# Weighted values of both sequences in 16 products of 128 rows, a turn in four small products, and new orders of the first and last stage

### Which function is being tuned?

```python
x = x + _L0_attn_ref(_layernorm(x, axis=-1), ...)
x = x + _L0_xattn_ref(_layernorm(x, axis=-1), ctx_1024, ctx_1024, ...)
...
def _L0_xattn_ref(q, k, v, Wq, Wk, Wv, Wo):
...
    scores = jnp.einsum('bhqd,bhkd->bhqk', qh, kh) / np.sqrt(D_K).astype(np.float32)
    causal = jnp.tril(jnp.ones((S, S), dtype=bool))
    scores = jnp.where(causal, scores, -jnp.inf)
    attn = jax.nn.softmax(scores, axis=-1)
    out = jnp.einsum('bhqk,bhkd->bhqd', attn, vh)
    out = out.transpose(0, 2, 1, 3).reshape(B, S, D_MODEL)
    return out @ Wo.T
```

### What does the change do?

The values of both sequences now lie in a tile `V18` with 18 columns for each pair of heads, 9 of each sequence, and zeros where rows and columns belong to different sequences; so one product over 128 rows gives 18 columns, and a tile of tokens needs 16 of them, into one bank. ScalarE writes the values in two copies. The turn of the result is four products of 64x64 with the identity, which put each part into its place, and ScalarE copies it once instead of three times. The order strings of the first and the last stage are new, with SLOT and BEGIN; the last stage's work is the same.

```diff
--- before.py
+++ after.py
@@ -76,24 +76,24 @@
 
 
 AB_ORDER = {
-    "pe": "X1 q4 y6 v5 W3 a12 J1 V3 s4 b12 p05 a22 O3 b22 u5 a32 T1 o3 b32 w3 G1 a42 D1 b42 t5 p14 x3 Z2",
-    "act": "O5 a34 o5 T3 a44 e16 D3 C3 t7 x5 X2 Z4 p16 q5 W4 a13 j2 J2 e06 v6 p06 a23",
-    "dve": "e4 q4 t04 xn2 ag1 m07 b3 y8 ss3 be3 U5 R3 d14 t14 s16 Q3 s06 so5 d24 s25 K3 t24 ep1 m16 N5 r7 st0 "
-           "n7 d34 t34 w5 st25 ag25 ep25 xn25 m3 d44",
-    "pool": "u07 rn3 ro5 u16 pw25 l3 pw1",
+    "pe": "s5 O4 a23 u6 b23 T2 v5 t6 o4 X1 a33 w4 G2 b33 D2 y6 a43 x4 b43 q4 p15 Z3 a12 J1 W3 b12 p05 V3",
+    "act": "o4 T2 t6 a33 X1 e05 D2 C2 a43 x4 e15 q4 Z3 a12 j1 J1 p15 W3 p05 O3 a22 v4",
+    "dve": "ep1 d14 b3 be3 t14 R3 U5 st0 Q3 s16 K3 so5 s25 s06 r7 n7 d24 N5 t24 m06 m16 w5 st25 ag25 ep25 ag0 "
+           "d34 t34 xn25 m3 e3 t03 q3 xn1 y7 d44 ss2",
+    "pool": "l3 rn2 ro4 u05 pw24 u15 pw0",
 }
 
 DE_ORDER = {
-    "pe": "T2 oF6 oG6 hD5 hJ6 G3 s2 oH6 hK6 J1 oJ6 oI6 hL6 p02 hN6 hM6 ct3 om3 hA5 oK6 oL6 p12 av3 u2 hO6 X10 "
-          "hP6 oM6 t2 gT5 oN6 oA5 w2 oB5 b25 oO6 oP6 oC5 hE5 xc2 hF5 X34 oD5 hH5 hG5 g2 g34 oE5 hC4 hB4 hI5 cs2",
-    "act": "kG7 kH7 g14 x36 g24 hH7 h25 kB6 hC6 kI7 kC6 hB6 hI7 T3 hJ7 kJ7 kD6 hD6 e03 ex4 vc3 hK7 e13 kK7 p03 "
-           "sq2 kL7 hL7 hM7 kM7 ct4 hN7 kN7 em4 kA6 p13 hA6 kO7 hO7 kP7 t3 hP7 X11 ln2 gT6 lx2 kE6 hE6 kF6 xc3 "
-           "X35 hG6 hF6",
-    "dve": "qn3 xD7 ge4 h25 ab4 m36 su6 ls4 rc6 rg6 ti6 v15 id6 xE7 cf6 cs4 gj4 e06 xF7 xG7 v25 dm4 mx4 c03 "
-           "st10 c13 mm4 C4 xH7 f16 v2 a2 xI7 h45 xJ7 f26 md4 x5 gk6 gs6 xK7 gm6 gr6 st35 ss2 gg6 ag10 a04 a14 "
-           "xL7 r3 a24 n3 ag35 a34 a44 ep35 hh4 s14 xM7 ep10 n02 xN7 w3 st23 ag23 ep23 b26 xn23 xA6 xn35 xB6 "
-           "xO7 s24 xC6 xn10 xP7",
-    "pool": "v36 d25 m04 m14 bo4 h56 h66 pw24 pw36 pw11 gb4",
+    "pe": "oH6 oI6 hA5 hL6 X10 ct3 hM6 p12 oK6 hN6 p02 oL6 om3 av3 u2 hP6 oM6 t2 hO6 gT5 oA5 w2 oB5 oN6 b25 hE5 "
+          "oO6 hF5 xc2 oP6 oD5 oC5 T1 X34 g2 oE5 hG5 oF5 hD4 hJ5 g34 hH5 cs2 hB4 oG5 hC4 hI5 G2 s1 hK5 J0 oJ5",
+    "act": "kA6 ct4 hL7 hM7 X11 hA6 sq2 kM7 p13 hN7 p03 kN7 em4 t3 kP7 ln2 hP7 hO7 gT6 kO7 kE6 lx2 vc2 xc3 hE6 "
+           "kF6 hF6 h24 X35 T2 g13 g23 kG6 hD5 hG6 x35 kH6 kD5 hJ6 kJ6 hH6 hB5 kB5 kI6 hI6 hC5 kK6 kC5 e12 ex3 "
+           "e02 hK6 kL6",
+    "dve": "xn11 xn24 xA7 xO8 h25 xB7 qn3 xn36 v15 xP8 xC7 xD7 v25 ge4 ab4 ls4 xE7 m36 xF7 cs4 su6 gj4 xG7 rc6 "
+           "h45 rg6 dm4 mx4 c13 ti6 id6 c03 mm4 cf6 C4 v2 e06 st10 xH7 a2 x5 xI7 xJ7 xK7 f16 st35 f26 gk6 xL7 "
+           "md4 ss2 a04 gs6 gm6 a14 a24 gr6 ag10 ep10 r3 ag35 n3 gg6 a34 ep35 a44 hh4 s14 xM7 n02 w3 st23 s24 "
+           "ag23 ep23 xN7 b26",
+    "pool": "h57 h67 d26 m15 m05 pw12 pw37 pw25 bo3 v36 gb5",
 }
 for _kind, _order in (("AB", AB_ORDER), ("DE", DE_ORDER)):
     MARKS[_kind] = {}
@@ -124,11 +124,11 @@
 MARKS["C1"] = {e: [ph for ph in MARKS["C1"][e] if ph not in NORM] for e in ENG}
 MARKS["C2f"] = dict(MARKS["C2"], dve=MARKS["C2"]["dve"] + ["x"])
 
-SLOT = {"ab": 12.999, "c": 11.246, "de": 24.357}
+SLOT = {"ab": 12.889, "c": 11.246, "de": 24.559}
 BEGIN = {
-    "ab": {"pe": 0.0, "act": -19.09, "dve": -26.15, "pool": -23.17},
-    "c": {"pe": 428.13, "act": 426.37, "dve": 418.35, "pool": 408.78},
-    "de": {"pe": 3171.62, "act": 3143.0, "dve": 3143.34, "pool": 3118.64},
+    "ab": {"pe": 0.0, "act": 3.0, "dve": -15.09, "pool": -2.23},
+    "c": {"pe": 431.53, "act": 429.17, "dve": 424.59, "pool": 414.39},
+    "de": {"pe": 3175.89, "act": 3154.36, "dve": 3145.63, "pool": 3098.9},
 }
 
 EMPTIED = {
@@ -148,7 +148,7 @@
 for _l in "1234":
     AB_EMPTIED.update({"a" + _l: ("act a" + _l,), "b" + _l: ("dve d" + _l,)})
 
-AB_PAIRS = ("G", "s", "u")
+AB_PAIRS = ("G", "s")
 
 DE_EMPTIED = {
     "X1": ("act X1",), "J": ("dve a", "dve v"), "T": ("act T",), "s": ("dve c0", "dve c1"), "p0": ("act p0",), "p1": ("act p1",),
@@ -245,6 +245,7 @@
         BIG = sb("BIG", [128, 25600])
         BUF = [BIG[:, 6400 * p:6400 * p + 6400] for p in range(4)]
         V9 = [sb(f"V9{p}", [128, 16 * 9]) for p in range(4)]
+        V18 = [sb(f"V18{p}", [128, 16 * 18]) for p in range(4)]
         V17 = [sb(f"V17{p}", [128, 8 * 17]) for p in range(3)]
         xn_ = [sb(f"xn{p}", [128, 128]) for p in range(4)]
         st_ = [sb(f"st{p}", [128, 4, 6]) for p in range(8)]
@@ -316,7 +317,7 @@
 
         names = [f"{s}_{e}{r}" for s, n in (("ab", 8), ("c", 12), ("de", 8)) for e in ENG for r in range(n)]
         names += [f"x{i}" for i in range(8)] + [f"c{i}" for i in range(8)] + ["k_" + s for s in SETS]
-        names += ["wat0", "wat1", "wq", "wf", "wm1", "wm2", "out", "const", "rope", "ones", "prime", "half", "shift"]
+        names += ["wat0", "wat1", "wq", "wf", "wm1", "wm2", "out", "const", "rope", "ones", "blank", "prime", "half", "shift"]
         sems = {n: ctx.enter_context(nc.semaphore("s_" + n)) for n in names}
         block = ctx.enter_context(nc.Block())
 
@@ -337,7 +338,7 @@
             b.xnB, b.xc, b.On, b.OT = two[:, 0:128], two[:, 128:384], two[:, 3456:3584], two[:, 3584:3712]
             b.k4, b.qT = two[:, 384:896], two[:, 896:1024]
             b.P, b.PT = ([two[:, 1408 + 1024 * n + 512 * i:1920 + 1024 * n + 512 * i] for i in range(2)] for n in range(2))
-            b.V9, b.sm, b.st, b.mv = V9[t % 4], sm_[t % 8], st_[t % 8], mv_[t % 8]
+            b.V9, b.sm, b.st, b.mv = V18[t % 4], sm_[t % 8], st_[t % 8], mv_[t % 8]
             return b
 
         def before(u, k):
@@ -676,10 +677,10 @@
                 elif ph == "u":
                     for m in ("v", "p0", "p1"):
                         w.wait_ge(*u.on("act", m))
-                    o = weighted16(u.bank[ph], b.PT, b.V9)
+                    o = weighted_wide(K, b.PT, b.V9)
                 elif ph == "t":
                     w.wait_ge(*u.on("dve", "n"))
-                    o = tr(K[:, 0:128], b.On)
+                    o = unturn_wide(K, b.On)
                 elif ph == "y":
                     w.wait_ge(*u.on("act", "t"))
                     o = mm(K[:, 0:128], b.OT, T["XWo"][:, :])
@@ -694,6 +695,22 @@
                     for g in range(4):
                         r, par = slice(32 * g, 32 * g + 32), 64 * (g % 2)
                         o = mm(half(bank[k + g // 2][par:par + 64, :], bb), qT[r, 64 * bb:64 * bb + 64], half(km[r, :], bb))
+                return o
+
+            def weighted_wide(K, PT, V):
+
+                for j in range(8):
+                    c = 128 * (j % 4) + 64 * (j // 4)
+                    for n in range(2):
+                        o = mm(K[64 * n:64 * n + 64, 18 * j:18 * j + 18], PT[n][:, c:c + 64], V[:, 144 * n + 18 * j:144 * n + 18 * j + 18])
+                return o
+
+            def unturn_wide(K, On):
+
+                for bb in range(2):
+                    for n in range(2):
+                        r, c = slice(64 * n, 64 * n + 64), slice(64 * bb, 64 * bb + 64)
+                        o = mm(K[r, c], On[r, c], ident[r, r])
                 return o
 
             def weighted16(k, PT, V):
@@ -981,7 +998,9 @@
                     o = copy(b.xc, K[:, 0:256])
                 elif ph == "v":
                     w.wait_ge("const", 2)
-                    o = copy(b.V9[:, :].rearrange("p (h d) -> p h d", d=9)[:, :, 0:8], K[:, 0:128].rearrange("p (h d) -> p h d", d=8))
+                    for n in range(2):
+                        r = slice(64 * n, 64 * n + 64)
+                        o = copy(b.V9[r, :].rearrange("p (h n d) -> p h n d", n=2, d=9)[:, :, n, 0:8], K[r, 0:128].rearrange("p (h d) -> p h d", d=8))
                 elif ph == "q":
                     w.wait_ge("k_b", 16 * len(SETS["b"]))
                     copy(b.qT, K[:, 0:128])
@@ -990,7 +1009,7 @@
                 elif ph[0] == "p":
                     o = copy(b.PT[int(ph[1])], K)
                 elif ph == "t":
-                    o = restore(b.OT, K)
+                    o = copy(b.OT, K[:, 0:128])
                 o.then_inc(u.name("act", ph, sems), 1)
 
             def act_c1(u, ph):
@@ -1273,10 +1292,10 @@
                     w.wait_ge(*u.on("dve", f"s{n}"))
                     o = red(sm[:, 3, 8 * n:8 * n + 8], g64(b.P[n]), ALU.max)
                 elif ph == "r":
-                    o = ve.reciprocal(sm[:, 4, 0:16].rearrange("p (n h) -> p n h", n=2), weighted(u)[:, :, :, 8])
+                    o = ve.reciprocal(sm[:, 4, 0:16].rearrange("p (n h) -> p n h", n=2), K[:, 0:144].rearrange("p (h n d) -> p n h d", n=2, d=9)[:, :, :, 8])
                 elif ph == "n":
                     w.wait_ge(*u.on("dve", "r"))
-                    o = tt(b.On.rearrange("p (n h d) -> p n h d", n=2, d=8), weighted(u)[:, :, :, 0:8],
+                    o = tt(b.On.rearrange("p (n h d) -> p n h d", n=2, d=8), K[:, 0:144].rearrange("p (h n d) -> p n h d", n=2, d=9)[:, :, :, 0:8],
                            sm[:, 4, 0:16].rearrange("p (n h) -> p n h", n=2).unsqueeze(3).broadcast_to([128, 2, 8, 8]), ALU.mult)
                 o.then_inc(u.name("dve", ph, sems), 1)
 
```

(10 more changed lines are left out.)

### Where does the old version spend its time?

How to read it: one execution, slowest core, us unless ns; L and a number is a source line. 1 busy time by engine, 2 the same in 40 slices (tenths; PEclk the granted TensorE clock), 3 DMA queues, 4 the chain that set the end, 5 groups by cost and what they waited for, 6 DMA issues and landing times.

```text
span 4187.5 us, 149316 instructions
## 1 busy us (share of the span) xinstructions
PE 4011.8 (96%) x61520; PEld 2984.8 (71%) x61520; DVE 3257.5 (78%) x9273; ACT 3507.5 (84%) x10255; POOL 2652.6 (63%) x2245
## 2 busy tenths in 40 slices
PE   7999989999999999999999999999999889999999
PEld 5766656666766666766766766766666568888888
DVE  4666679998888888888888888888888567777675
ACT  3555579999999999999999999999999756666665
POOL 3444467887777777777777777787777433333331
PEclk9888889999999999999999999999999889999999
DMA  3000000000000000000000000000000100000000
GB/s 107 4 4 4 4 2 5 5 4 5 29 4 5 5 16 18 3 5 5 30 5 5 3 30 5 5 4 5 8 30 10 32 4 5 5 4 4 5 4 7
DMA packets 65246, 46.33 MB, mean 11 GB/s; under 512 B 29220, under 2 KB 63032, under 8 KB 63800
## 3 DMA queue, kind: packets, MB, share of 16 engines
q1 hardware_dynamic: 64568, 36.78, 3.0%
HBM read 28.48 MB, written 2.10 MB: 7 GB/s over the span
## 4 chain that ended last, share of the span: by engine, by line
PE 39%; ACT 37%; DVE 6%; issue 2%; POOL 0%; ACTq 0%; POOLq 0%; DVEq 0%
PE ps L573 33%; ACT BIG L929 17%; ACT BIG L921 14%; PE ps L577 6%; ACT ps L921 3%; ACT L936 3%; DVE BIG L1169 3%; DVE sm L1180 1%; ACT sm L929 1%; DVE BIG L1177 1%; DVE BIG L1174 1%; POOL BIG L1591 0%; ACT XS L921 0%; DVE y_sb L1174 0%; DVE st L1357 0%
## 5 line engine op out<-in xcount | busy, mean ns | idle before, releaser
L573 PE MATMUL ps<-WB,BIG 128*128 128x128 f32 (+2 forms) x8576 | 1933.0, 363 | 36.8 <-DVE BIG L1177 34.1
L921 ACT ACTIVATE BIG<-ps 128x512 f32<-128x512 f32 (+6 forms) x3296 | 1545.0, 525 | 373.7 <-PE ps L577 201.7
L1591 POOL TENSOR_TENSOR BIG<-BIG,sm 128x512 f32<-128x512 f32 (+1 forms) x864 | 1221.5, 1425 | 545.4 <-DVE sm L1344 325.5
L573 PEld LDWEIGHTS ps<-WB,BIG 128*128 128x128 f32 (+1 forms) x8576 | 1147.1, 192 | 379.0 <-issue 232.1
L1591 POOL TENSOR_TENSOR BIG<-BIG 128x512 f32<-128x512 f32 x768 | 969.1, 1279 | 143.0 <-DVE BIG L1169 143.0
L1180 DVE TENSOR_REDUCE sm<-BIG 128x8 f32<-128x512 f32 (+3 forms) x1472 | 872.7, 611 | 148.2 <-ACT BIG L929 143.4
L577 PE MATMUL ps<-t_ident,BIG 128*128 128x128 f32 (+1 forms) x6016 | 890.6, 280 | 50.5 <-DVE BIG L1174 20.6
L577 PEld LDWEIGHTS ps<-t_ident,BIG 128*128 128x128 f32 (+1 forms) x6016 | 715.5, 144 | 310.5 <-issue 171.2
L573 PEld LDWEIGHTS ps<-BIG 64*64 64x64 f32 (+2 forms) x37888 | 612.5, 131 | 363.3 <-issue 81.6
L573 PE MATMUL ps<-BIG 64*64 64x64 f32 (+4 forms) x37888 | 736.5, 225 | 65.6 <-issue 21.3
L929 ACT ACTIVATE BIG<-ps,sm 128x64 f32<-128x64 f32 (+1 forms) x3104 | 693.9, 378 | 6.0 <-DVE sm L1180 2.3
(11 more groups left out here) (117 smaller groups left out, 2742.4 us busy)
## 6 DMA issues: line engine op xcount, KB each, us to landing
WB<-in_Wqkv SPq DMA_DIRECT2D x6, 1536.0 KB, 7.2
XS<-y_sb SPq DMA_DIRECT2D x96, 63.0 KB
y_sb<-in_ctx SPq DMA_DIRECT2D x16, 256.0 KB, 3.7
WB<-in_Wo SPq DMA_DIRECT2D x6, 512.0 KB, 9.0
x_sb<-in_x SPq DMA_DIRECT2D x8, 256.0 KB, 4.6
WB<-in_F_W SPq DMA_DIRECT2D x1, 2048.0 KB, 9.6
WB<-in_F_W SPq DMA_DIRECT2D x8, 256.0 KB, 4.9
out<-x_sb SPq DMA_DIRECT2D x8, 256.0 KB, 2.3
```

What stands on the lines that cost most here:

```text
L573: return te.matmul(o, l, r, start=start, stop=stop, skip_group_check=not check)
L921: return se.activation(o, i, ACT.Copy)
L1591: return pe_.tensor_tensor(o, a, b, op)
```

### How long did it take before?

| | |
|---|---|
| time, median of 3 | 4194.47 us (4191.34 to 4196.38) |
| profiled execution | 4189.46 us, span 4187.5 us |
| TensorE (PE) busy | 4011.8 us, 96% |
| ScalarE (ACT) busy | 3507.5 us, 84% |
| VectorE (DVE) busy | 3257.5 us, 78% |
| GpSimd (POOL) busy | 2652.6 us, 63% |
| mean granted clock of TensorE | 0.974 |

### What was expected?

TensorE was taken to set the first stage's pace; 10 us gained there and nothing to a few us counted in the last stage made 10 us in total, so 4184 us, 8 times in 10 between 4163 and 4203.

### Did it help?

About level: a run takes 0.3% less time than it did.

The kernel after takes 4183.76 us (median of 20, 4177.09 to 4190.1), beside 4195.43 us of the kernel before in the same runs; the ratio is 0.997 (95% interval 0.9963 to 0.9977), so it is faster by 0.3%. The profiled execution has a span of 4175.1 us, beside 4187.5 before. The total hides a gain in the first stage and a loss in the last.

A forecast was written before the change was run, and what follows sets the result against it.

The forecast's parts named there:

- 10 us from the first stage: First stage: TensorE gives back 0.3 to 0.45 us a tile, 0.3 counted, about 10 us over 32 tiles.
- TensorE sets the pace of the first stage: First stage, 100 to 400 us: TensorE busy 274.25 of 300 us, VectorE and ScalarE far below.
- the granted clock of the first stage was taken as given: First stage: the clock of 0.86 was read from the profile; no change of it was counted.
- idle time in issue: First stage: 3.8 us idle over 13 tiles was counted into the old products; no separate gain was claimed.
- 0.13 to 0.33 us a tile less in the products: First stage: weighted products go from 1.48 us a tile to 1.15 to 1.35 us, at 36 to 42 ns a record.
- the turn gains 0.16 us: First stage: turning the result goes from two records, 0.45 us, to eight of about 36 ns, 0.29 us.
- the first stage's ScalarE work and bank are off the path: First stage: ScalarE drops two 0.21 us quarter copies, gains one, at half load; one bank gives slack, not time.
- the last stage keeps its time or gains: Last stage: same work in a new order, counted as nothing to a few us of gain, at best some 30 us.
- a second wait of half a microsecond a tile: Last stage: new order holds TensorE again, 16 us over 32 tiles, giving 4201 us; chance of slower 0.18.
- the regular wait: Last stage: TensorE waits 19.0 us in 500 us, a microsecond a tile, for a VectorE result.

### Why was the prediction right in its time and wrong in its parts?

**The time was right by luck, because two misses cancelled.** 4184 us was forecast and 4183.8 us measured, faster by 0.3%. The forecast was 10 us from the first stage and nothing to a few us from the last. The new products with everything else as before gave 4158.2 us beside 4189.9 us, about 32 us of gain, and the new order of the last stage took 20 to 26 us of that away: with only that order put back the full change took 4158.2 us instead of 4183.8 us.

**Right: TensorE sets the pace of the first stage.** It was busy for 274.25 of 300 us before and 279.77 with the products alone.

**Wrong step: the granted clock of the first stage was taken as given.** This is the main cause of the gain. The clock was 0.86 from 100 to 400 us before and 0.99 with the new products. At levels of 0.5 and 1 that is 84 us at half clock (300 times twice 0.14) against 6 us. Products whose shape and number did not change ran faster for it: those of 32 rows by 128 columns took 303 ns instead of 393, and with nothing new but the products and the turn the first stage ended at 523.9 us instead of 568.4.

What in the old products held the clock down is shown in part. With the new products cut to 64 rows, at the same number and the same duration, the clock went from 0.99 to 0.95 and the stage got 10 us longer (this edit also put ones in place of zeros, which was not tried by itself). With these issued twice it was 0.85, with 6.5 us of idle time in issue, and the stage ended at 583.5 us, 50 us later than with them issued once, of which the added products themselves are 33 us (33.2 ns for 32 more records in 31 tiles). With 128 rows and 32 records of another small product added, idle time in issue was 22.5 us and the clock 0.97. So gaps in issue are not needed for a low clock, nor are they alone enough; more products over 64 rows brought it down, from 0.95 to 0.85. But 32 records of them in 1.11 us a tile gave 0.95, and the old 64 records in 1.18 us gave 0.86: how much of that difference is their number, their 9 columns or the gaps of 20.4 us is open.

The Trainium skill, TensorE: Matmul & The Clock Gate, Part 1 (The HAM clock gate), says that the default state is throttled and that activity releases the throttle. By that rule this trace agrees in its two levels and in the fall behind a gap (0.50 from 219 us on, behind 1.04 us idle); but the busy time of TensorE was as high with 64 rows (282.37 of 300 us at 0.95) as with 128 (279.77 at 0.99), and with the 64-row products issued twice the clock fell at 356 us with TensorE busy without a pause from 352.91 us on. So busy time in the profile does not foretell the clock; there the measurement decides.

**Wrong step: 0.13 to 0.33 us a tile less in the products.** Counting records gave 1.48 us before, since it put all idle time near the products on them. The records themselves were 18.4 ns each, 1.18 us a tile; the new ones are 35.0 ns each, as the nearest row had it, and 1.12 us. The products give back 0.06 us a tile.

**Wrong step: the turn gains 0.16 us.** It was counted as two records. A transpose is one record here (16 a tile, 200 in the trace where 13 tiles pass); the four products with the identity are eight. In the timeline this turn and the four behind it took 0.62 us, and with the new turn 0.87 us: it costs 0.25 us a tile, 8 us in all. By the products and the turn alone the first stage would have lost some 6 us (an estimate from these two rows), and the idle time in all stayed near 36 us, so what is left for the gain is the clock.

**Partly seen: idle time in issue.** It stood at 20.4 us from 60 to 520 us before and at 9.6 us with the new products. It goes with short records issued one behind the other: with 32 records put back behind the new products it was 22.5 us, and the kernel 26 us slower, at a clock of 0.97. The number of records is not all: with as many in the run, but 64 of them 33.2 ns long instead of 18.4, it was 6.5 us. Other waits grew, for ScalarE and VectorE, so that the idle time in all stayed near 36 us in that stretch. Whether the fetch of instructions makes these gaps was not tried.

**Not contradicted: the first stage's ScalarE work and bank are off the path; and nothing came of its new order.** ScalarE was busy for 174.45 of 300 us with the products alone; no run took its copies or the bank by themselves. With the old order the stage ended at 523.9 us, with the new one at 526.4, and with the last stage's order put back the kernel took 4158.2 us either way. The new order had less idle time in issue (3.0 us) and more waits for other engines (33.8 us instead of 26.0).

**Wrong step: the last stage keeps its time or gains.** The risk was named, a second wait of half a microsecond a tile, and put at 16 us and a chance of 0.18; it is what happened, at 0.85 us a tile (25.6 instead of 24.8). The prediction read the regular wait of TensorE as one for a VectorE result; it is for a bank that VectorE has to empty. It grew from 1.0 to 1.4 us, a second one of 0.16 us for ScalarE came, and the rest, some 0.3 us a tile, shows as busy time of TensorE (24.1 us a tile instead of 23.8), which is not explained. The new order also brought a meeting of engines: a 16-column product of VectorE, 0.16 us before, took 1.17 us behind a GpSimd multiplication that had started 0.13 us ahead of it. The Trainium skill, SBUF — State Buffer, section SBUF: two separate sides, says that a VectorE operation with two SBUF inputs and a GpSimd operation that reads SBUF lock each other out for the whole instruction, and whichever starts first wins. By that rule the trace agrees: before, the product started 0.03 us ahead of GpSimd and was not held. But with this product moved clear and the wait for the bank down to 0.6 us, the kernel still took 4183.8 us, so it is not shown to be the cause; which of the new order's waits is, stays open.

### What carries over to other kernels?

Read the granted clock of each stage before counting instructions: where it is below 1, a run of small products that use few rows of TensorE may cost more by the clock that follows than by its own time, and fewer products over more rows can pay even when the time in them stays the same (here 1.18 and 1.12 us a tile). When a change comes with a new order of a stage that it doesn't need, time the two apart; here the parts were worth 32 us of gain and some 20 us of loss. A wait that one reads off the profile and takes away need not be the one that sets the tile's time.

### What did the runs show that was not expected?

- Rows that only add zeros cost no time here: a product over 128 rows, half of them zeros for the sequence at hand, takes 35.0 ns a record, and over 64 rows 34.7 ns, and the clock of the stage is 0.99 with the first and 0.95 with the second.
- The clock can fall with TensorE busy: with the 64-row products issued twice it fell 11 times from 100 to 400 us, three of them with TensorE busy in the whole of the three microseconds before, while behind a gap of 1.32 us in the kernel with the products alone it stayed at 1.00.
- Transposes in float32 are one record here (16 a tile), products are two (eight for the four with the identity).
- Moving steps so that no long run of small products is left removed the idle time in issue (20.4 to 0.6 us) and still took the kernel to 4269.1 us, with 39.0 us of waits for VectorE and a clock of 0.75.
- In the first stage, too, a step of VectorE slowed down with the new order: the normalization in front of the turns went from 0.35 to 0.96 us on average and TensorE waited 10.1 us for it, yet the kernel took 4158.2 us with either order of this stage.
